# Turning the first ten token tiles on TensorE, and a new order of steps in the first key block

**Profile.** How to read it: one execution, slowest core, us unless ns; L and a number is a source line. 1 busy time by engine, 2 the same in 40 slices (tenths; PEclk the granted TensorE clock), 3 DMA queues, 4 the chain that set the end, 5 groups by cost and what they waited for, 6 DMA issues and landing times.

```text
span 1329.2 us, 18689 instructions; the slowest of 8 cores (1301.3 to 1329.2 us)
## 1 busy us (share of the span) xinstructions
PE 1143.0 (86%) x6280; PEld 580.2 (44%) x6280; DVE 574.2 (43%) x1273; ACT 465.8 (35%) x900; POOL 268.6 (20%) x443
## 2 busy tenths in 40 slices
PE   4778879749989898898988669699996999999987
PEld 1355545324434343343433224244553666665533
DVE  2345335425666665566676654421111111111566
ACT  2234233323543543454546444421321222222200
POOL 4101201121022111222122022260021221121531
PEclk9889889889999998899999979899998999999988
DMA  9937842994767867785969666499189999999977
GB/s 163 236 72 158 203 88 66 205 196 107 140 167 148 167 139 150 152 206 130 184 123 210 94 129 121 89 182 166 40 206 196 214 218 219 213 220 225 325 253 263
DMA packets 258956, 225.43 MB, mean 170 GB/s; under 512 B 197284, under 2 KB 203556, under 8 KB 258856
## 3 DMA queue, kind: packets, MB, share of 16 engines
q0 software_dynamic: 52976, 129.02, 45.0%
q1 hardware_dynamic: 205880, 95.14, 33.8%
HBM read 172.22 MB, written 51.38 MB: 168 GB/s over the span
## 4 chain that ended last, share of the span: by engine, by line
PE 51%; DMA 17%; DVE 12%; ACT 9%; issue 6%; SPq 4%; POOL 0%; DVEq 0%; ACTq 0%; POOLq 0%
PE po L605 9%; PE sp L1089 9%; PE po L1114 8%; PE sp L790 8%; PE sp L542 5%; DMA PT<-P 5%; PE po L484 4%; PE po L1174 4%; DMA XT<-XN 3%; DVE per_unit L560 3%; PE po L666 3%; ACT P L572 3%; SPq L287 2%; DMA O<-xkv 2%; DMA gb<-Y,lohi 2%
## 5 line engine op out<-in xcount | busy, mean ns | idle before, releaser
L605 PE MATMUL po<-XN,PT 128*128 128x512 bf16 x1088 | 257.7, 391 | 42.3 <-DMA PT<-P 28.2
L542 PE MATMUL sp<-XT,QT 128*128 128x512 bf16 x1088 | 252.1, 384 | 34.4 <-DMA XT<-XN 31.4
L605 PEld LDWEIGHTS po<-XN,PT 128*128 128x128 bf16 x1088 | 107.4, 100 | 183.3 <-issue 69.1
L542 PEld LDWEIGHTS sp<-XT,QT 128*128 128x128 bf16 x1088 | 105.2, 99 | 163.1 <-issue 44.5
L1127 DVE COPY ys<-po 128x1024 f32<-128x1024 f32 x35 | 42.9, 1225 | 230.7 <-PE po L1114 211.2
L790 PE MATMUL sp<-QT,WGU 128*128 128x512 bf16 x512 | 116.7, 389 | 5.2 <-DVE HB L805 5.2
L570 ACT ACTIVATE per_unit<-nm,s_q 128x1 f32<-128x1 f32 x72 | 21.2, 295 | 260.8 <-DVE nm L567 117.5
L618 DVE SCALAR_TENSOR_TENSOR O<-O,per_unit,po 128x512 f32<-128x512 f32 x112 | 80.4, 742 | 49.8 <-PE po L605 48.4
L484 PE MATMUL po<-XT,M 128*128 128x256 bf16 x512 | 67.8, 299 | 27.7 <-DMA XT<-XN 15.2
L1096 ACT ACTIVATE hT<-sp 128x640 bf16<-128x640 f32 x64 | 45.0, 703 | 113.5 <-PE sp L1089 113.5
L560 DVE TENSOR_REDUCE per_unit<-sp 128x1 f32<-128x1024 f32 (+1 forms) x72 | 83.5, 1160 | 1.6
(11 more groups left out here) (147 smaller groups left out, 1348.8 us busy)
## 6 DMA issues: line engine op xcount, KB each, us to landing
Y<-ys SPq DMA_DIRECT2D x40, 512.0 KB, 7.9
O<-xkv POOLq DMA_DIRECT2D x64, 256.0 KB, 5.3
xs<-xkv POOLq DMA_DIRECT2D x60, 256.0 KB, 4.4
G<-zero POOLq DMA_DIRECT2D x16, 640.0 KB, 8.6
xn<-G SPq DMA_DIRECT2D x8, 1280.0 KB, 20.2
xr<-xkv POOLq DMA_DIRECT2D x16, 512.0 KB, 4.8
W<-w1p POOLq DMA_DIRECT2D x32, 256.0 KB, 15.5
W<-w2p POOLq DMA_DIRECT2D x32, 256.0 KB, 20.6
```

The source lines that it names most:

```text
L542: fn = lambda e, d=d, h=h: e.matmul(sp[j][:, h * 512:h * 512 + 512], QT[:, d * 2048 + t * 128:d * 2048 + t * 128 + 128], XT[kb % 2][:, h * ...
L605: fn = lambda e, c=c, h=h, i=i: e.matmul(ring[i], PT[p][:, c * 128:c * 128 + 128], XN[kb % 2][:, c * 1024 + h * 512:c * 1024 + h * 512 + 5 ...
```

**Old kernel.**

- time, median of 3 runs: 1340.0 us (1338.53 to 1341.4)
- the profiled execution: 1330.74 us
- its span (slowest core, core 1): 1329.2 us
- spans of the cores: 1301.3 to 1329.2 us
- TensorE (PE) busy: 1143.0 us, 86% of the span
- VectorE (DVE) / ScalarE (ACT) busy: 574.2 / 465.8 us
- PE share of the chain that ended last: 51% (DMA 17%, DVE 12%, ACT 9%)
- PE busy, 0 to 25 us: 10.44 us, granted clock 0.93, DMA share 0.93
- PE busy, 25 to 60 us: 25.11 us, granted clock 0.88, DMA share 1.12
- PE busy, 60 to 85 us: 16.84 us, granted clock 0.68, DMA share 0.58
- PE busy, 260 to 300 us: 22.50 us, granted clock 0.84, DMA share 1.14

**Computes.**

```python
h = layernorm(x)                                  # x: (2, 8192, 1024)
q, k, v = split(h @ W + b)                        # W: (1024, 3072)
p = softmax(where(causal, q @ k.T / 32, -9e15))
x = x + p @ v
h = layernorm(x)
p2 = softmax(h @ router_w); topw, topi = top_k(p2, 2)       # 8 experts
routed = sum over the two experts of topw * (silu(h @ w1[e]) @ w2[e])
gate, up = split(h @ shared_gate_up)
x = x + routed + sigmoid(h @ shared_gate_w) * ((silu(gate) * up) @ shared_down)
```

**Change tried.** The identity and tiles 0, 4, 1, 2, 3 are loaded first; the loads of tiles 5 to 7 and of query tiles 2 and 3 are issued when the seventh weight chunk has landed. These ten tiles are normalized on VectorE and turned on TensorE (`pe_turn`: eight transposes into one PSUM bank and one eviction by ScalarE): five between the products of M, three behind the first projection, two behind the first scores. M is built in seven banks, its eighth row apart. In the first key block the steps of later query tiles are queued nine, nine and then five at a time, and a projection now comes behind `av`; it is taken from the same units.

```diff
+    k_id0 = SP.dma(lambda e: e.dma_start(out=ident0[:], in_=idenh), d_const[8])
+    for j in (0, 4, 1, 2, 3):
         ln_load(kv[0, j], SP)
...
-    first = ln_steps([kv[0, j] for j in range(4)])
-    for s in first:
-        s()
-    for j in range(4, 8):
+    k_mask = SP.dma(lambda e: e.dma_start(out=mask[:], in_=maskh), d_const[1])
+
+    SP.wait((d_wq[6].sem, 32))
+    for j in (5, 6, 7):
         ln_load(kv[0, j], SP)
     ln_load(own[2], SP)
     ln_load(own[3], SP)
-    k_mask = SP.dma(lambda e: e.dma_start(out=mask[:], in_=maskh), d_const[1])
     k_iota = SP.dma(lambda e: e.dma_start(out=iota8[:], in_=iotah), d_const[2])
     k_tri = SP.dma(lambda e: e.dma_start(out=tri[:], in_=trih), d_tri)
...
+    def pe_turn(jb, b, free):
+        PE.wait(jb["normed"], k_id0, free)
+        for d in range(8):
+            fn = lambda e, d=d: e.transpose(bank_bf[b][:, d * 128:d * 128 + 128],
+                                            jb["xn"][:, d * 128:d * 128 + 128], ident0[:])
+            if d < 7:
+                PE.quiet(fn)
+        k = PE.do(fn)
+        jb["turned"] = ACT.do(lambda e: e.activation(
+            out=jb["xt"], in_=bank_bf[b].rearrange("p (d n) -> p d n", d=8), func=AF.Identity), k)
+        return jb["turned"]
...
+    lead = [kv[0, j] for j in (0, 4, 1, 2, 3)]
+    free7 = None
+    for i in range(len(lead) + 1):
+        if i < len(lead):
+            ln_stats(lead[i])
+        if i > 0:
+            ln_norm(lead[i - 1], True)
+    turn_at = {3: [0], 5: [1], 6: [2], 7: [3]}
     for c in range(8):
         PE.wait((d_wq[c].sem, 32))
-        for b in range(8):
-            if c == 7:
-                tok[b] = PE.do(mm_m(0, b, c))
-            else:
-                PE.quiet(mm_m(0, b, c))
-    m_free = [evict_m(0, b, tok[b]) for b in range(8)]
-    more = ln_steps([kv[0, j] for j in range(4, 8)] + [own[2], own[3]])
-    for b in range(8):
-        PE.wait(m_free[b])
-        for c in range(8):
-            PE.wait((d_wk[c].sem, 16))
-            if c == 7:
-                tok[b] = PE.do(mm_m(1, b, c))
-            else:
-                PE.quiet(mm_m(1, b, c))
-        m_free[b] = evict_m(1, b, tok[b])
-        for s in more[b * 2:b * 2 + 2]:
-            s()
-    for s in more[16:]:
-        s()
...
-    PE.wait(m_free[0], m_free[1], m_free[2], k_bb, k_ones)
+        for r in range(7):
+            mm_m(0, r, r, c)
+        for i in turn_at.get(c, []):
+            free7 = pe_turn(lead[i], 7, free7)
+    m_free = [evict_m(0, r, r, r % 2) for r in range(7)]
+    free7 = pe_turn(lead[4], 7, free7)
+    second = [kv[0, 5], kv[0, 6], kv[0, 7], own[2], own[3]]
+    for i in range(4):
+        if i < 3:
+            ln_stats(second[i])
+        if i > 0:
+            ln_norm(second[i - 1], True)
+    PE.wait(free7)
+    for c in range(8):
+        mm_m(0, 7, 7, c)
+    free7 = evict_m(0, 7, 7, True)
+    for c in range(8):
+        PE.wait((d_wk[c].sem, 16))
+        for r in range(7):
+            if c == 0:
+                PE.wait(m_free[r])
+            mm_m(1, r, r, c)
+    m_free = [evict_m(1, r, r, r % 2) for r in range(7)]
+
+    PE.wait(free7, k_bb, k_ones)
     for o, W_, s0 in ((0, WKT, 0), (1, WQT, 8)):
...
+    PE.wait(m_free[0])
+    for c in range(8):
+        mm_m(1, 7, 0, c)
+    k_start = m_tok[1, 7]
...
+    for jb in second[:3]:
+        i = ring_n[0] % 3
+        ring_n[0] += 1
+        ring_free[i] = pe_turn(jb, 4 + i, ring_free[i])
+    k_bvr0 = DVE.do(lambda e: e.tensor_copy(bvr[:], bvs[:]), *[(d_const[4 + i].sem, 16) for i in range(4)])
+    k_bvr = DVE.do(lambda e: e.tensor_tensor(out=bvr[64:128, :], in0=bvs[64:128, :], in1=bvr[64:128, :],
+                                             op=ALU.subtract), k_bvr0)
+    p_free[2] = k_bvr
+    k_e640 = DVE.do(lambda e: e.tensor_scalar(out=e640[:], in0=iota8[:], scalar1=float(CAP), scalar2=None,
+                                              op0=ALU.mult), k_iota)
+    k_taken = [DVE.do(lambda e: e.tensor_copy(taken[:], e640[:]), k_e640)]
+    for jb in second[3:]:
+        ln_stats(jb)
+        ln_norm(jb, True)
     x = 0
     while x < n_units or x <= max(retire_at):
         if x < n_units:
             kb, t = units[x]
             qk(x)
-            if kb == 0 and t in project_at:
-                project(project_at.index(t) + 1)
+            if x == 0:
+                for jb in second[3:]:
+                    i = ring_n[0] % 3
+                    ring_n[0] += 1
+                    ring_free[i] = pe_turn(jb, 4 + i, ring_free[i])
         if 0 <= x - 2 < n_units:
             av(x - 2)
+        if x < 16 and x in project_at:
+            project(project_at.index(x) + 1)
         if x < n_units:
             softmax(x)
...
+            POOL.wait(own[3]["turned"])
...
-                n = -(-len(first_steps) // max(1, 8 - x)) if first_steps else 0
+                n = 9 if x < 2 else 5
                 for s in first_steps[:n]:
```

More of the change, by code:

```diff
@@ L147, in build_program @@
     bvs = at("bvs", 512, F32, 196608)
+    ident0 = at("ident0", 128, BF16, 190464)
     singles = small("singles", 8)
@@ L357, in build_program @@
                       d_const[4 + i], z0)
-    for j in range(4):
+    k_id0 = SP.dma(lambda e: e.dma_start(out=ident0[:], in_=idenh), d_const[8])
+    for j in (0, 4, 1, 2, 3):
         ln_load(kv[0, j], SP)
@@ L383, in build_program @@
     ln_load(own[3], SP)
-    k_mask = SP.dma(lambda e: e.dma_start(out=mask[:], in_=maskh), d_const[1])
     k_iota = SP.dma(lambda e: e.dma_start(out=iota8[:], in_=iotah), d_const[2])
     k_tri = SP.dma(lambda e: e.dma_start(out=tri[:], in_=trih), d_tri)
[L389 to L392, removed]
-        return DVE.do(lambda e: e.tensor_scalar(out=dst, in0=bank[b], scalar1=1.0 / 32.0, scalar2=None,
-                                                op0=ALU.mult), tok)
@@ L396, in mm_m @@
[L396 to L400, removed]
+    bank_bf = [v.bitcast(BF16) for v in bank]
+    def pe_turn(jb, b, free):
[9 more added lines that the diff above has]
+        return jb["turned"]
@@ new lines, in build_program, with mm_m, evict_m @@
+    m_tok = {}
+    def mm_m(h, r, b, c):
+        fn = lambda e: e.matmul(bank[b], WQT[:, c * 1024 + r * 128:c * 1024 + r * 128 + 128],
+                                WKT[:, c * 1024 + h * 512:c * 1024 + h * 512 + 512], start=(c == 0), stop=(c == 7))
+        if c == 7:
+            m_tok[h, r] = PE.do(fn)
+        else:
+            PE.quiet(fn)
+    def evict_m(h, r, b, on_act):
+        dst = M[:, r * 1024 + h * 512:r * 1024 + h * 512 + 512]
+        if on_act:
+            return ACT.do(lambda e: e.activation(out=dst, in_=bank[b], func=AF.Identity, scale=1.0 / 32.0), m_tok[h, r])
+        return DVE.do(lambda e: e.tensor_scalar(out=dst, in0=bank[b], scalar1=1.0 / 32.0, scalar2=None,
+                                                op0=ALU.mult), m_tok[h, r])
@@ L409, in build_program @@
-    more = ln_steps([kv[0, j] for j in range(4, 8)] + [own[2], own[3]])
-    for b in range(8):
-        PE.wait(m_free[b])
-        for c in range(8):
-            PE.wait((d_wk[c].sem, 16))
-            if c == 7:
-                tok[b] = PE.do(mm_m(1, b, c))
-            else:
-                PE.quiet(mm_m(1, b, c))
-        m_free[b] = evict_m(1, b, tok[b])
-        for s in more[b * 2:b * 2 + 2]:
-            s()
-    for s in more[16:]:
-        s()
-    a = DVE.do(lambda e: e.tensor_copy(bvr[:], bvs[:]), *[(d_const[4 + i].sem, 16) for i in range(4)])
@@ L436, in build_program @@
                 fn = lambda e, d=d, c=c, o=o, W_=W_, s0=s0: e.matmul(
-                    bank[o][:, d:d + 1], W_[:, c * 1024 + d * 128:c * 1024 + d * 128 + 128],
+                    bank[7][:, 8 * o + d:8 * o + d + 1], W_[:, c * 1024 + d * 128:c * 1024 + d * 128 + 128],
                     bqk_bf[:, s0 + c:s0 + c + 1], start=(c == 0), stop=(c == 7))
[L439 to L442, removed]
+                PE.quiet(fn)
     for c in range(8):
-        fn = lambda e, c=c: e.matmul(bank[2][:, 0:1], ones[:], bb_bf[:, c:c + 1], start=(c == 0), stop=(c == 7))
+        fn = lambda e, c=c: e.matmul(bank[7][:, 16:17], ones[:], bb_bf[:, c:c + 1], start=(c == 0), stop=(c == 7))
         if c == 7:
@@ L448, in build_program @@
             PE.quiet(fn)
-    k_u = DVE.do(lambda e: e.tensor_scalar(out=u_sb[:], in0=bank[0][:, 0:8], scalar1=1.0 / 32.0, scalar2=None,
-                                           op0=ALU.mult), k_uw)
-    k_w = DVE.do(lambda e: e.tensor_scalar(out=w_bf[:], in0=bank[1][:, 0:8], scalar1=1.0 / 32.0, scalar2=None,
-                                           op0=ALU.mult))
[L453 to L457, removed]
+    PE.wait(m_free[0])
+    for c in range(8):
+        mm_m(1, 7, 0, c)
+    k_start = m_tok[1, 7]
+    k_u = DVE.do(lambda e: e.tensor_scalar(out=u_sb[:], in0=bank[7][:, 0:8], scalar1=1.0 / 32.0, scalar2=None,
+                                           op0=ALU.mult), k_b0)
```

(16 more changed lines are left out.)

**Outcome.** Faster: a run takes 1.0% less time than it did.

The changed kernel took 1322.94 us (median of 4 runs, 1319.8 to 1329.35) against 1339.26 us (4 runs, 1335.96 to 1341.4). The ratio is 0.9896 with a 95% interval of 0.9855 to 0.9938: faster by 13.9 us (8.3 to 19.4); the two medians by themselves differ by 16.3 us, which lies in that interval.

The account below looks back on a forecast made before the run. The prediction took the start to be bound by a chain of waits with TensorE idle. Its terms, 7 - 5 + 10, gave 12 us, of which 10 us was kept for likely loss at the key-block change: 1330 us, range 1318 to 1340.

Parts of the forecast that it names:

- The first projection starts some 7 us earlier: At the start: most of two TensorE waits, about 11.6 us, goes, less about 4 us of added work.
- The two waits named: TensorE waits before the bias products and first query projection, 5.7 and 5.9 us, from queue order; most was to go.
- the price set against them: At the start: about 4 us for five transposes and a last row of M at the end.
- Five more tiles on the path cost 5 us, at 1.02 us for an eviction: The other five tiles, turned on the path behind M, add about 5 us at 1.02 us per eviction.
- 10 of the 15.2 us of waits for turned tiles go: At four query projections: the probabilities product runs ahead of the wait and tiles are normalized earlier, saving 10 us.
- the strongest way to slower: Steps queued further ahead block VectorE and ScalarE on unlanded loads, delaying softmax and evictions; about 1345 us, slower 0.12.
- Some of the gain is lost at the change of key blocks: TensorE waits 13.98 us there for turned keys with DMA saturated; of 12 us gained, 10 us is kept.
- The sum, 7 - 5 + 10: At the start: 7 us earlier projection, minus 5 us for five tiles, plus 10 us of projection waits, 12 us.

**Why the prediction was right, and where its steps were wrong.**

The prediction was faster by about 10 us, 1330 us with a range of 1318 to 1340; measured were 1322.94 us and a gain of 13.9 us (8.3 to 19.4). Direction and range held.

The main cause of the outcome is the new order of the first key block, and it works together with the new start. The order breaks a serial loop in which four of the query projections waited for their tiles to be turned by DMA, which the SyncE queue issued behind the turn of the probabilities of a unit: 15.9 us of TensorE's waits before the change, none after it (medians of the eight cores, as are the waits below unless a slowest core is named). With the new start kept and the old order put back, the kernel took 1.0043 times the time before; with both it took 0.9896, so given the new start the order is worth about 20 us. With the order changed alone it took 0.9962, so given the new order the start is worth about 9 us (each value to within some 8 us). The profiles say why: with the new order the start brings the first projection 5.4 us forward (72.0 to 66.6 us) and what lies behind the first key block moves with it, by 5.8 us; with the old order TensorE's waits behind the first projection grow from 43.1 to 49.1 us and eat it. Either half of the order does most of it: with the steps of later query tiles queued at the old pace the ratio was 0.9910, with the projections put back ahead of the product of probabilities 0.9923.

Point by point (the value mark is the start of the first value-weight product, which comes shortly behind the change of key blocks; it came at 323.2 us before and 312.6 us after):

- *The first projection starts some 7 us earlier.* It started 4.5 us earlier (71.1 to 66.6 us, medians of the cores). The two waits named, ahead of the bias products and of the first projection, did go, from 5.7 and 5.9 us to none and 0.84 us on the slowest cores. What was mis-sized is the price set against them, about 4 us for five transposes between the products of M and a last row of M at the end. It was about 6: TensorE waited 6.7 us for evictions of the turned tiles (4.9 and 1.8 us on the slowest core), and all of M but the second half of its last row was done at 59.2 us, where the whole of M had been done at 55.9; the half row at the end took another 2.69 us.
- *Five more tiles on the path cost 5 us, at 1.02 us for an eviction.* On the slowest core they cost 8.1 us, and evictions were not the price. Three tiles were turned in 1.50 us; the other two took 6.6 us, 5.0 of them a wait for their normalization, which the change had put behind the first projection.
- *10 of the 15.2 us of waits for turned tiles go.* All of them went (15.9 us), but 6.8 us came back as waits on evictions and 3.3 us as longer waits for turned probabilities. Steps queued further ahead made VectorE stand at the statistics of a tile whose load took 7.06 us to land, with the eviction that TensorE needed behind them; with the old pace put back this wait fell to under 1 us. It was the mechanism named as the strongest way to slower, and it was there, only smaller than the gain.
- *Some of the gain is lost at the change of key blocks.* It was not: the wait there for turned keys was 9.1 us before and 9.5 after, and all of TensorE's waits from the last projection to the value mark were 19.7 and 20.4 us. The value mark, which lies behind it, came 10.6 us earlier.
- *The sum, 7 - 5 + 10, in which each part is worth the same whatever the others do.* This step failed, and that its total came out well was luck: the first two terms, measured, are 4.5 - 8.1 in place of 7 - 5, while the projections' own products, at which the sum put nothing, ran 6.8 us shorter. With the new start alone the value mark was 1.8 us later, with the order alone 4.8 us earlier, with both 10.6. Started earlier, the old loop still waits for its DMA turns (18.9 us), and the wait for the normalization of two tiles, 4.6 us, has moved into it. Normalizing these two earlier, with the start alone, ended the last projection 5.5 us sooner, but brought the value mark only 1.4 us forward, so how much of the start's failure it explains stays open; in the changed kernel it brought nothing.

A count of the same stretch: between the first projection and the value mark TensorE's waits fell from 43.1 to 38.9 us. With the 4.5 us of the start that is 8.7 of the 10.6 us; the rest is shorter busy time, since the 512 products of the projections took 61.0 us in place of 67.8 on the slowest cores. Before the change, a projection that began behind a long wait for its tile also ran slower:

```profile
149.24 9.62 PE L484 MATMUL po<-XT,M 128*128 128x256 bf16 x64 [6.32 <-DMA XT<-XN]
```

It took 9.62 us at a granted clock of 0.73; the next two longest waits, 5.36 and 3.08 us, were followed by 8.91 us at 0.79 and 8.53 us at 0.83. After the change the same work without a wait took 7.15 us at 1.00. Not every wait did this: with the new start alone, a projection behind a wait of 2.55 us took 7.15 us at 1.00 too. From 160 to 215 us TensorE was busy without a gap at a granted clock of 1.00; from 160 to 220 before, it was busy 51.49 of 60 us at 0.94. Whether the 3 us between the mark's gain and that of the whole time are real can't be told from these intervals.

The Trainium skill, "VectorE: DVE Perf Modes", section "The three transpose paths", gives 390 ns for a 128x128 bf16 transpose on TensorE and 1309 ns on the DMA crossbar; its section "Rules for kernel authors" advises TensorE where PSUM will do. The trace agrees that TensorE is the faster and differs in the figure: one such transpose on TensorE took 219 ns (median of 80), the eight of a whole tile 0.61 to 1.06 us and their eviction 1.03 us, while the DMA turn of a whole tile before took 3.8 us from issue to landing (median, up to 17.1). Yet the new start, of which this faster path is a part, gained nothing while the old loop behind it was kept (ratio 1.0043).

**What to carry to other kernels.**

Value a reordering by the chain it sits in, not by the waits it names: an earlier start pays only if the stage behind it can run earlier too, so ask of each part what it is worth without the others. When work is moved out of a start-up phase, look at which queue takes it up; two small normalizations placed behind the first projection held TensorE for 4.6 us, as long as the start had gained (4.5 us). Queueing the consumers of loads further ahead on an engine that works in order trades one wait for another: the faster pace took away 5.3 us of waits for turned tiles and brought 6.8 us of waits for late evictions. Look also at what runs behind a wait: here a projection took up to 9.62 us behind one and 7.15 us without.

**What the runs showed of the hardware that was not expected.**

One DMA turn of probabilities took 19.95 us from issue to landing on the slowest core after the change, where the median of such turns from 60 to 260 us was 4.2 us and the shortest 2.5. From 120 to 150 us, around it, the DMA share was 1.04 with 254 GB/s moved: GpSimd had issued query and key loads and the zeroing of a buffer in one burst (117 to 129 us). The Trainium skill, "DMA: Bandwidth & Descriptors", section "Issuing engines are not separate DMA queues", says that transfers started by different engines run on the same 16 DMA engines and interleave; the trace agrees, in that a turn issued by SyncE took 19.95 us while GpSimd's transfers filled the engines. No run here took the burst away, so that it caused the 19.95 us is argued, not shown.
